# Two expert layers of a hybrid transformer kernel: all weights and routing weights loaded at once, expert loop unrolled, routing brought forward

## The chip, the cores and the metric

One core of a Trainium2 chip runs the whole program. The metric is the device time of one execution in microseconds (us), lower is better. PE is TensorE (matmuls), DVE is VectorE, ACT is ScalarE, POOL is GpSimd, SP is SyncE, which issues the DMAs here.

## The reference

```python
x = x + attn_a(layernorm(x)); x = x + ffn(layernorm(x))
x = x + attn_b(layernorm(x)); x = x + ffn(layernorm(x))
# x is (2, 1024, 128); ffn has 2 shared and 8 routed experts, HID 256, top 2
def _ffn(x, w1, w2, w3):
    return jax.nn.silu(x @ w1.T) * (x @ w3.T) @ w2.T
logits = xf @ router_w.T + expert_bias
rw, sel = top_k(logits, 2); rw = softmax(rw)
combine = einsum('tk,tke->te', rw, one_hot(sel, 8))
out = sum over e of combine[:, e, None] * _ffn(xf, w1[e], w2[e], w3[e])  + the shared experts
```

Every expert is computed for all 2048 tokens and weighed by its routing weight, which is zero for most tokens.

## The kernel before, in words

The program is attention A, an expert layer (`e1`), attention B, and a second expert layer (`e2`, same code and same weights). The change touches `experts` alone.

An expert layer starts with a layernorm that leaves the normalised input transposed, split into a rounded high part `xh` and a low part `xl`. In the block beside it (`prepare`) SP loads the weights of the first two experts and POOL splits them into `wh` and `wl` (`split`, lines 745 to 750). Each product is then made of three matmuls (high by low, low by high, high by high).

The layer has ten experts, the two shared ones first, and 2048 tokens in four parts of 512. This text calls one expert's part a **quarter**, 40 in a layer, numbered n, and one half of a hidden layer in a quarter a **step**, 80 in a layer, numbered w. Step w on PE is `up(w)`: six matmuls, three into each of two banks of PSUM. ACT applies Silu (line 879) and later rounds the gated product (`high`, line 883); DVE multiplies (`gate`, line 903) and forms the rest (`low`, line 907). Quarter n on PE ends with `down(n)`: six matmuls (lines 845 to 847). DVE then multiplies the result by the routing weights (`weigh`, line 917, for shared experts by ones that POOL wrote), and POOL adds it to `acc` (line 813). PE runs ahead: it does up(2n+3) and up(2n+4) before down(n). PE may start up(w) when gate(w-2) is done.

Weights and routing weights have two buffers each. SP's list (lines 781 to 795) is in order: after POOL has split expert e, load expert e+2 (384 KB); after the last product of expert e was weighed, load the routing weights of routed expert e (1 MB: one row of 2048 numbers, copied to all 128 partitions from DRAM, in pieces of 512 bytes). For e = 0 that waits for the routing first: logits after the third step, 19 small operations on DVE (`route(s)`, two in each of most steps), an Exp on ACT, a transpose on PE (line 863) and a copy on DVE at step 15 (line 980), then a store to DRAM (line 791). The pairs of experts are a hardware loop; the first and the last pair stand outside it.

At the end PE transposes the 16 tiles of `acc` (line 871), and DVE adds them to `X` (line 991).

Of the kernel before, what the change touches and what calls it, by code (L numbers as in the profile page):

```python
# [4 lines left out]
P = 128  # L5
# [12 lines left out]
C = 512  # L18
# [682 lines left out]
def experts(nc, tag, X, xh, xl, PS, d, ident, cw_dram):  # L701

    WC = 3 * HID
    with ExitStack() as c:
# [7 lines left out]
        G = [sb(f"G{i}", [P, C], f32) for i in range(4)]  # L717
        Gh = [sb(f"Gh{i}", [P, C], f32r) for i in range(4)]
        Gl = [sb(f"Gl{i}", [P, C], f32r) for i in range(4)]
        tmp = [sb(f"tmp{i}", [P, C], f32) for i in range(2)]  # L720
        acc = sb("acc", [P, N], f32)
        h_ready, silu_ready, g_ready, gh_ready, gl_ready, y_ready, tmp_ready, acc_ready, w_hi, w_ready, tr, held = (
            sem(n) for n in ("h_ready", "silu_ready", "g_ready", "gh_ready", "gl_ready", "y_ready", "tmp_ready",
                             "acc_ready", "w_hi", "w_ready", "tr", "held"))
        w_ld = [sem(f"w_ld{j}") for j in range(2)]
        cw_ld = [sem(f"cw_ld{j}") for j in range(2)]
        NI = NX // 2
# [12 lines left out]
            sem(n) for n in ("r_ld", "r_split", "logits", "low_logits", "routed", "exp_ready", "cmb_tr", "cT_ready", "cw_st"))  # L740
        wide = lambda a: a.unsqueeze(2).broadcast_to([P, NT, NE])
        rows = lambda a: a.unsqueeze(1).broadcast_to([P, NT, NE])
        DIF, CMB = 12, 18

        def split(pool, e, i, j):
            pool.wait_ge(w_ld[j], 16 * (i + 1))
            hold(pool, held)
            nc.gpsimd.tensor_copy(wh[j][:, :], raw[j][:, :]).then_inc(w_hi, 1)  # L748
            pool.wait_ge(w_hi, e + 1)
            nc.gpsimd.tensor_tensor(wl[j][:, :], raw[j][:, :], wh[j][:, :], ALU.subtract).then_inc(w_ready, 1)  # L750

        def prepare(block):
            @block.sync
            def _(sp):
                for j in range(2):
                    sp.dma_start(raw[j][:, :], d["f_w"][j]).then_inc(w_ld[j], 16)
                sp.dma_start(rw[:, :], d["router"]).then_inc(r_ld, 16)
                sp.dma_start(bias[:, :], d["ebias"].broadcast_to([P, NE])).then_inc(r_ld, 16)
                sp.dma_start(rank[:, :], d["rank"].broadcast_to([P, NE])).then_inc(r_ld, 16)

            @block.gpsimd
            def _(pool):
                split(pool, 0, 0, 0)
# [4 lines left out]
                split(pool, 1, 0, 1)  # L768
# [4 lines left out]
        def each_pair(eng, body):  # L773
            body(0, True, False)
            with eng.Fori(1, NI - 1) as i:
                body(i, False, False)
            body(NI - 1, False, True)

        @block.sync
        def _(sp):  # L780
            def body(i, first, last):
                if last:
                    return
                for j in range(2):
                    e = i * 2 + j
                    sp.wait_ge(w_ready, e + 1)
                    sp.dma_start(raw[j][:, :], d["f_w"][e + 2]).then_inc(w_ld[j], 16)
                    if first and j == 0:
                        sp.wait_ge(cT_ready, 1)

                        sp.dma_start(cw_dram.rearrange("t e p -> (t e) p"), cT[:, :]).then_inc(cw_st, 16)
                        sp.wait_ge(cw_st, 16)
                    sp.wait_ge(tmp_ready, e * 4 + 4)
                    sp.dma_start(cw[j][:, :].rearrange("p (t q) -> p t q", q=P),
                                 cw_dram[:, e, :].unsqueeze(0).broadcast_to([P, NT, P])).then_inc(cw_ld[j], 16)
            each_pair(sp, body)

        @block.gpsimd
        def _(pool):
            for j in range(2):  # L800
                nc.gpsimd.memset(cw[j][:, :], 1.0).then_inc(cw_ld[j], 16)

            def body(i, first, last):
                for j in range(2):
                    for t in range(4):
                        n = i * 8 + j * 4 + t
                        a = acc[:, t * C:(t + 1) * C]
                        pool.wait_ge(tmp_ready, n + 1)
                        if first and j == 0:
                            nc.gpsimd.tensor_copy(a, tmp[t % 2][:, :]).then_inc(acc_ready, 1)  # L810
                        else:
                            pool.wait_ge(acc_ready, n - 3)
                            nc.gpsimd.tensor_tensor(a, a, tmp[t % 2][:, :], ALU.add).then_inc(acc_ready, 1)  # L813
                    if not last:

                        split(pool, i * 2 + j + 2, i + 1, j)
            each_pair(pool, body)

        @block.tensor
        def _(pe):  # L820
            def up(i, w):

                j, t, hh = (w // 8) % 2, (w // 2) % 4, w % 2
                if w % 8 == 0:
                    pe.wait_ge(w_ready, i * 2 + w // 8 + 1)
                if not (isinstance(i, int) and i == 0 and w < 2):
                    pe.wait_ge(g_ready, i * 16 + w - 1)
                x = slice(t * C, (t + 1) * C)
                for bk, col in ((hh, hh * P), (2 + hh, HID + hh * P)):
                    cs = slice(col, col + P)  # L830
                    nc.tensor.matmul(PS[:, bk, :], wh[j][:, cs], xl[:, x], start=True, stop=False)  # L831
                    nc.tensor.matmul(PS[:, bk, :], wl[j][:, cs], xh[:, x], start=False, stop=False)  # L832
                    ins = nc.tensor.matmul(PS[:, bk, :], wh[j][:, cs], xh[:, x], start=False, stop=True)  # L833
                ins.then_inc(h_ready, 1)

            def down(i, first, n):

                j, t = n // 4, n % 4
                pe.wait_ge(gl_ready, i * 16 + 2 * n + 2)
                if not first or n >= 2:  # L840
                    pe.wait_ge(tmp_ready, i * 8 + n - 1)
                for hh in range(2):
                    cs = slice(2 * HID + hh * P, 2 * HID + hh * P + P)
                    s = (2 * n + hh) % 4
                    nc.tensor.matmul(PS[:, 4 + n % 2, :], wh[j][:, cs], Gl[s][:, :], start=hh == 0, stop=False)  # L845
                    nc.tensor.matmul(PS[:, 4 + n % 2, :], wl[j][:, cs], Gh[s][:, :], start=False, stop=False)  # L846
                    ins = nc.tensor.matmul(PS[:, 4 + n % 2, :], wh[j][:, cs], Gh[s][:, :], start=False, stop=hh == 1)  # L847
                ins.then_inc(y_ready, 1)

            for w in range(3):  # L850
                up(0, w)
            for t in range(NT):
                o = PS[:, 6, t * 2 * NE:(t + 1) * 2 * NE]
                x = slice(t * P, (t + 1) * P)
                nc.tensor.matmul(o, xl[:, x], rwp[:, :], start=True, stop=False)
                ins = nc.tensor.matmul(o, xh[:, x], rwp[:, :], start=False, stop=True)
            ins.then_inc(logits, 1)

            def body(i, first, last):
                for n in range(8):  # L860
                    if first and n == 6:
                        pe.wait_ge(routed, CMB + 1)
                        nc.tensor.transpose(PS[:, 7, 0:P], flat(cmb), ident[:, :]).then_inc(cmb_tr, 1)
                    for w in (2 * n + 3, 2 * n + 4):
                        if not last or w < 16:
                            up(i, w)
                    down(i, first, n)
            each_pair(pe, body)
            pe.wait_ge(acc_ready, 4 * NX)
            for t in range(NT):  # L870
                ins = nc.tensor.transpose(PS[:, t // 4, (t % 4) * P:(t % 4 + 1) * P], acc[:, t * P:(t + 1) * P], ident[:, :])  # L871
                if t % 4 == 3:
                    ins.then_inc(tr, 1)

        @block.scalar
        def _(act):
            def silu(i, w):
                act.wait_ge(h_ready, i * 16 + w + 1)
                nc.scalar.activation(sl[w % 4][:, :], PS[:, w % 2, :], ACT.Silu).then_inc(silu_ready, 1)  # L879

            def high(i, w):
                act.wait_ge(g_ready, i * 16 + w + 1)
                nc.scalar.activation(Gh[w % 4][:, :], G[w % 4][:, :], ACT.Copy).then_inc(gh_ready, 1)

# [564 lines left out]
```

## Time and profile before

| | |
|---|---|
| median of 3 runs | 1688.87 us (1688.76 to 1691.67) |
| the profiled execution, its own time | 1689.69 us |
| its span | 1687.8 us |
| first expert layer, from the first matmul on | 393.2 to 583.6 us |
| second expert layer | 1487.1 to 1682.1 us |
| PE / DVE / ACT / POOL busy, whole span | 90% / 81% / 58% / 31% |

Times inside the profile count from the start of its span. The busy shares are means over four different stages; the two expert layers take some 23% of the span.

### The profile page before, as it was taken

To read this page: it belongs to the slowest core of one execution; us is meant where nothing else is said; L and a number is where in the kernel's file an instruction comes from. 1 tells how busy PE (TensorE), PEld (TensorE's weight loads), DVE (VectorE), ACT (ScalarE), POOL (GpSimd) and SP (SyncE) were. 2 spreads that over 40 slices of the span, in tenths; PEclk is the share of its full clock that TensorE was granted. 3 is DMA by queue.
4 is the path that set the end of the run, shared out by engine and by line. 5 is a ranking of instruction groups with operands and counts; after the bars stand their busy time and mean duration, and the time that the engine had idled before them with its cause. 6 is when DMAs were issued, how large, how long until landed. Compare 5 with 4: busy or idle time off the path is not lost. (4 is left out here: it accounts for less than half of the span.)

```text
span 1687.8 us, 26397 instructions
## 1 busy us (share of the span) xinstructions
PE 1514.8 (90%) x8338; PEld 1206.9 (72%) x8338; DVE 1360.0 (81%) x2220; ACT 982.4 (58%) x1690; POOL 522.8 (31%) x485
## 2 busy tenths in 40 slices
PE   4289999977799786999999999999999999787997
PEld 3145556546688554888888888888888888665886
DVE  6287777636798835999999999999999999766886
ACT  2045555554355344777777777777777777443553
POOL 4402211122354432233332233332233330013543
PEclk9599999997999987999999999999999999888999
DMA  3600100000344364343223343223343223003374
GB/s 108 183 1 22 36 20 20 1 20 11 61 88 89 79 238 106 76 88 83 54 50 86 76 87 80 56 51 79 83 87 77 56 54 75 20 10 70 78 84 60
DMA packets 81001, 113.82 MB, mean 67 GB/s; under 512 B 6834, under 2 KB 59058, under 8 KB 80819
## 3 DMA queue, kind: packets, MB, share of 16 engines
q1 hardware_dynamic: 80082, 109.98, 29.1%
q10 hardware_dynamic: 864, 3.15, 0.6%
q8 instruction: 31, 0.51, 0.1%
q14 instruction: 24, 0.19, 0.0%
HBM read 46.86 MB, written 15.86 MB: 37 GB/s over the span
## 5 line engine op out<-in xcount | busy, mean ns | idle before, releaser
L242 ACT ACTIVATE ab_PTh<-PS 128x512 fp32r<-128x512 f32 x512 | 278.7, 596 | 213.5 <-PE PS L196 213.5
L248 DVE TENSOR_TENSOR ab_PTl<-PS,ab_PTh 128x512 fp32r<-128x512 f32 x512 | 329.4, 685 | 30.1 <-ACT ab_PTh L242 19.6
L222 DVE TENSOR_REDUCE ab_nmax<-PS 128x1 f32<-128x1024 f32 x256 | 311.0, 1215 | 30.7 <-PE PS L184 30.7
L228 ACT ACTIVATE ab_probs<-PS,ab_nmax 128x1024 f32<-128x1024 f32 x256 | 286.7, 1120 | 2.6 <-DVE ab_nmax L222 2.6
L196 PE MATMUL PS<-ident,ab_probs 128*128 128x128 f32 x2048 | 266.5, 273 | 0.1
L196 PEld LDWEIGHTS PS<-ident,ab_probs 128*128 128x128 f32 x2048 | 237.6, 141 | 27.9 <-issue 1.1
L182 PE MATMUL PS<-ab_K,ab_QS 128*128 128x512 f32 x512 | 224.0, 438 | 13.3 <-PEq L1130 12.4
L659 DVE TENSOR_REDUCE pa_NMP<-PS 128x4 f32<-128x512 f32 x288 | 176.4, 683 | 64.9 <-PE PS L539 64.2
L184 PE MATMUL PS<-ab_K,ab_QS 128*128 128x512 f32 x512 | 202.3, 395 | 0.0
L213 PE MATMUL PS<-ab_PTl,ab_V 128*128 128x512 f32 x512 | 201.9, 394 | 0.0
L213 PE MATMUL PS<-ab_PTh,ab_V 128*128 128x512 f32 x512 | 200.5, 392 | 0.8 <-ACT ab_OT L258 0.8
L1097 POOL TENSOR_TENSOR ab_T<-ab_T 128x1024 f32<-128x1024 f32 x32 | 78.8, 2464 | 391.3 <-DVE ab_T L1085 391.3
L630 ACT ACTIVATE ca_PT<-PS 128x1024 f32<-128x1024 f32 (+1 forms) x192 | 149.0, 810 | 83.4 <-PE PS L570 81.7
L879 ACT ACTIVATE e_sl<-PS 128x512 f32<-128x512 f32 x160 | 95.8, 598 | 161.2 <-PE PS L833 161.2
L903 DVE TENSOR_TENSOR e_G<-e_sl,PS 128x512 f32<-128x512 f32 x160 | 109.1, 682 | 54.9 <-ACT e_sl L879 53.9
L831 PE MATMUL PS<-xl,e_wh 128*128 128x512 f32 x320 | 130.9, 409 | 24.9 <-DVE e_G L903 19.1
L907 DVE TENSOR_TENSOR e_Gl<-e_G,e_Gh 128x512 fp32r<-128x512 f32 x160 | 144.7, 904 | 0.2
L813 POOL TENSOR_TENSOR e_acc<-e_acc,e_tmp 128x512 f32<-128x512 f32 x72 | 94.4, 1312 | 138.0 <-DVE e_tmp L917 135.6
L643 POOL TENSOR_SCALAR_AFFINE_SELECT ca_PT<-ca_PT 128x256 f32<-128x256 f32 x128 | 52.0, 407 | 256.8 <-ACT ca_PT L630 254.3
L832 PE MATMUL PS<-xh,e_wl 128*128 128x512 f32 x320 | 128.2, 401 | 0.0
L833 PE MATMUL PS<-xh,e_wh 128*128 128x512 f32 x320 | 128.0, 400 | 0.0
L182 PEld LDWEIGHTS PS<-ab_K,ab_QS 128*128 128x128 f32 x512 | 97.7, 191 | 25.0 <-issue 12.8
(188 smaller groups left out, 2668.8 us busy)
## 6 DMA issues: line engine op xcount, KB each, us to landing
e_cw<-cw SPq DMA_DIRECT2D x16, 1024.0 KB, 16.2
ab_K<-ab_rh SPq DMA_DIRECT2D x64, 256.0 KB, 5.0
ab_K<-ab_T SPq DMA_DIRECT2D x64, 256.0 KB, 5.1
ab_QS<-ab_rh SPq DMA_DIRECT2D x32, 256.0 KB, 3.0
ab_QS<-ab_T SPq DMA_DIRECT2D x32, 256.0 KB, 3.7
ab_VS<-v_b SPq DMA_DIRECT2D x16, 512.0 KB, 4.2
e_raw<-in_f_w SPq DMA_DIRECT2D x20, 384.0 KB, 16.2
v_b<-ab_probs SPq DMA_DIRECT2D x8, 512.0 KB, 2.6
```

Source lines behind the costliest of these rows:

```text
L182: ins = nc.tensor.matmul(out, q, K1[j][:, h * C:h * C + n], start=True, stop=causal and not last)
L184: ins = nc.tensor.matmul(out, q, K2[j][:, h * C:h * C + n], start=False, stop=True)
L196: ins = nc.tensor.transpose(PS[:, TB[m % PL0], (kt - a) * P:(kt - a + 1) * P], prob[k % 2][:, kt * P:(kt + 1) * P], ident[:, :])
L213: ins = nc.tensor.matmul(PS[0:vm, 6, q0:C], V[j][:, kt, :], part[:, kt, q0:C], start=kt == 0 and part is PTh[g], stop=kt == nk - 1 and par ...
L222: nc.vector.tensor_reduce(nmax[:, k % 4:k % 4 + 1], src, AX.X, ALU.max, negate=True).then_inc(A.max_ready, 1)
L228: nc.scalar.activation(prob[k % 2][:, 0:w], flat(bank(k))[:, 0:w], ACT.Exp, bias=nmax[:, k % 4:k % 4 + 1], scale=1.0, **kw).then_inc(A.p_r ...
L242: nc.scalar.activation(part(k, PTh, a, b), src(m, a, b), ACT.Copy).then_inc(A.ph_ready, 1)
L248: nc.vector.tensor_tensor(part(k, PTl, a, b), src(m, a, b), part(k, PTh, a, b), ALU.subtract).then_inc(A.pl_ready, 1)
L630: nc.scalar.activation(PT[t % NPB][:, :, off:C], PS[:, bk:bk + 2, off:C], ACT.Exp).then_inc(p_ready, 1)
L659: nc.vector.tensor_reduce(NMP[G % 2][:, :, qt, kt:kt + 1], o4, AX.X, ALU.max, negate=True).then_inc(m_free, 1)
L831: nc.tensor.matmul(PS[:, bk, :], wh[j][:, cs], xl[:, x], start=True, stop=False)
L907: nc.vector.tensor_tensor(Gl[w % 4][:, :], G[w % 4][:, :], Gh[w % 4][:, :], ALU.subtract).then_inc(gl_ready, 1)
```

## The change

In `experts`, the loop over pairs is written out. One buffer `W` holds the weights of all ten experts, loaded beside the layernorm; `wh` and `wl` have three buffers. One buffer `cw` holds the routing weights of all eight routed experts. They are loaded in one run of eight DMAs after the store, and their arrivals are counted on four semaphores: expert 0 alone, expert 1 alone, 2 to 4 together, 5 to 7 together (`cw_part`). The results of the shared experts are copied or added by DVE straight into `Y` with no weights and no POOL. Routing steps are three at a time in steps 1 to 5, 7 and 8; the Exp stands after step 6; the transpose stands ahead of up(14), into the bank that up(14) will use, and PE waits for DVE's copy of it. The final transposes wait for one part of the tokens at a time.

The core of the diff, where removed lines that are printed above are left out:

```diff
-        raw = [sb(f"raw{j}", [P, WC], f32) for j in range(2)]
-        wh = [sb(f"wh{j}", [P, WC], f32r) for j in range(2)]
-        wl = [sb(f"wl{j}", [P, WC], f32r) for j in range(2)]
-        cw = [sb(f"cw{j}", [P, N], f32) for j in range(2)]
+        W = sb("W", [P, NX, WC], f32)
+        wh = [sb(f"wh{j}", [P, WC], f32r) for j in range(WBUF)]
+        wl = [sb(f"wl{j}", [P, WC], f32r) for j in range(WBUF)]
+        cw = sb("cw", [P, NE, N], f32)
...
+        cw_part = lambda e: min(e, 1 + (e + 1) // 3)
...
-        def split(pool, e, i, j):
-            pool.wait_ge(w_ld[j], 16 * (i + 1))
...
+        TURN = 14
+        def split(pool, i):
+            j = i % WBUF
+            pool.wait_ge(w_ld[min(i, 2)], 16 if i < 2 else 16 * (NX - 2))
+            if i >= WBUF:
+                pool.wait_ge(y_done, 4 * (i - WBUF) + 4)
+            nc.gpsimd.tensor_copy(wh[j][:, :], W[:, i, :]).then_inc(w_hi, 1)
+            pool.wait_ge(w_hi, i + 1)
+            nc.gpsimd.tensor_tensor(wl[j][:, :], W[:, i, :], wh[j][:, :], ALU.subtract).then_inc(w_ready, 1)
...
+                for i in range(1, NX):
+                    sp.dma_start(W[:, i, :], d["f_w"][i]).then_inc(w_ld[min(i, 2)], 16)
...
+            sp.wait_ge(cT_ready, 1)
+            sp.dma_start(cw_dram.rearrange("t e p -> (t e) p"), cT[:, :]).then_inc(cw_st, 16)
+            sp.wait_ge(cw_st, 16)
+            for i in range(NE):
+                sp.dma_start(cw[:, i, :].rearrange("p (t q) -> p t q", q=P),
+                             cw_dram[:, i, :].unsqueeze(0).broadcast_to([P, NT, P])).then_inc(cw_ld[cw_part(i)], 16)
...
+            split(pool, 2)
+            split(pool, 3)
+            for n in range(4 * SH, NQ):
+                y = Y[:, n % 4 * C:(n % 4 + 1) * C]
+                pool.wait_ge(y_taken, n + 1)
+                if n >= 4 * SH + 4:
+                    pool.wait_ge(y_out, n - 4 * SH - 3)
+                nc.gpsimd.tensor_tensor(y, y, tmp[n % 4][:, :], ALU.add).then_inc(y_out, 1)
+                if n % 4 == 0 and n // 4 + 2 < NX:
+                    split(pool, n // 4 + 2)
...
+                if w == TURN:
+                    pe.wait_ge(routed, CMB + 1)
+                    nc.tensor.transpose(PS[:, hh, 0:P], flat(cmb), ident[:, :]).then_inc(cmb_tr, 1)
+                    pe.wait_ge(cT_ready, 1)
...
+            up(0)
+            up(1)
+            pe.wait_ge(r_split, 2)
...
             ins.then_inc(logits, 1)
...
+            for w in range(2, AHEAD):
+                up(w)
+            for n in range(NQ):
+                for w in (2 * n + AHEAD, 2 * n + AHEAD + 1):
+                    if w < NW:
+                        up(w)
+                down(n)
+            for t in range(4):
+                pe.wait_ge(y_out, NQ - 4 * SH - 3 + t)
+                for a in range(4):
+                    col = t * C + a * P
+                    ins = nc.tensor.transpose(PS[:, t, a * P:(a + 1) * P], Y[:, col:col + P], ident[:, :])
+                ins.then_inc(tr, 1)
...
+            for w in range(NW):
+                act.wait_ge(h_ready, w + 1)
+                if w >= 4:
+                    act.wait_ge(g_ready, w - 3)
                 nc.scalar.activation(sl[w % 4][:, :], PS[:, w % 2, :], ACT.Silu).then_inc(silu_ready, 1)
...
+                if w > 0:
+                    high(w - 1)
+                if w == 6:
+                    act.wait_ge(routed, DIF + 1)
+                    nc.scalar.activation(e, dif, ACT.Exp).then_inc(exp_ready, 1)
+            high(NW - 1)
...
+            def take(n):
+                x, t = n // 4, n % 4
+                y, o = Y[:, t * C:(t + 1) * C], PS[:, 4 + n % 2, :]
+                dve.wait_ge(y_done, n + 1)
+                if x == 0:
+                    ins = nc.vector.tensor_copy(y, o)
+                elif x < SH:
+                    dve.wait_ge(y_taken, n - 3)
+                    ins = tt(y, y, o, ALU.add)
+                else:
+                    if t == 0:
+                        e = x - SH
+                        dve.wait_ge(cw_ld[cw_part(e)], 16 * sum(cw_part(i) == cw_part(e) for i in range(NE)))
+                    if n >= 4 * SH + 4:
+                        dve.wait_ge(y_out, n - 4 * SH - 3)
+                    ins = tt(tmp[n % 4][:, :], o, cw[:, x - SH, t * C:(t + 1) * C], ALU.mult)
+                ins.then_inc(y_taken, 1)
+            def low(w):
+                dve.wait_ge(gh_ready, w + 1)
+                tt(Gl[w % GBUF][:, :], G[w % GBUF][:, :], Gh[w % GBUF][:, :], ALU.subtract).then_inc(gl_ready, 1)
+            gate(0)
+            for w in range(NW):
+                if w + 1 < NW:
+                    gate(w + 1)
+                low(w)
+                if w >= 3 and w % 2 == 1:
+                    take((w - 3) // 2)
+                if 1 <= w <= 5:
+                    for s in range(3 * w - 3, min(3 * w, DIF + 1)):
+                        route(s)
+                if w in (7, 8):
+                    for s in range(13 + 3 * (w - 7), 16 + 3 * (w - 7)):
+                        route(s)
+                if w == TURN - 3:
+                    dve.wait_ge(cmb_tr, 1)
+                    nc.vector.tensor_copy(cT[:, :], PS[:, TURN % 2, 0:P]).then_inc(cT_ready, 1)
+            take(NQ - 1)
+            for t in range(4):
+                dve.wait_ge(tr, t + 1)
+                x = flat(X[:, 4 * t:4 * t + 4, :])
+                nc.vector.tensor_tensor(x, x, PS[:, t, :], ALU.add)
```

## Rows read from the trace of the kernel before

**Rows 1.** The head of the page.
```profile
span 1687.8 us, 26397 instructions
```
**Rows 2.** Windows over the two expert layers: length, busy time of each engine (instructions), granted clock, DMA share, GB/s.
```profile
393.20:578.50 185.30, 173.57 (x753) 140.62 (x753) 148.53 (x221) 93.91 (x164) 77.53 (x57) 0.97 0.32 63
...
1487.10:1682.40 195.30, 179.16 (x769) 145.39 (x769) 148.18 (x225) 93.74 (x164) 78.46 (x58) 0.94 0.40 60
```
**Rows 3.** Timeline of PE, first layer: start, duration, instruction, idle before and releaser.
```profile
405.92 0.39 PE L845 MATMUL PS<-e_Gl,e_wh 128*128 128x512 f32 x1
...
410.00 0.39 PE L845 MATMUL PS<-e_Gl,e_wh 128*128 128x512 f32 x1
...
422.32 0.50 PE L831 MATMUL PS<-xl,e_wh 128*128 128x512 f32 x1 [1.29 <-DVE e_G L903]
...
433.56 0.39 PE L845 MATMUL PS<-e_Gl,e_wh 128*128 128x512 f32 x1
```
**Rows 4.** The same timeline at its longest wait, 447 to 460 us.
```profile
455.70 0.80 PE L831 MATMUL PS<-xl,e_wh 128*128 128x512 f32 x1 [8.38 <-DVE e_G L903]
...
459.38 0.39 PE L833 MATMUL PS<-xh,e_wh 128*128 128x512 f32 x1
```
**Rows 5.** Timeline of DVE around the same wait.
```profile
436.19 0.28 DVE L980 COPY e_cT<-PS 128x128 f32<-128x128 f32 x1
...
443.23 0.68 DVE L907 TENSOR_TENSOR e_Gl<-e_G,e_Gh 128x512 fp32r<-128x512 f32 x1
454.36 0.69 DVE L917 TENSOR_TENSOR e_tmp<-PS,e_cw 128x512 f32<-128x512 f32 x1 [10.45 <-DMA e_cw<-cw]
454.97 0.68 DVE L903 TENSOR_TENSOR e_G<-e_sl,PS 128x512 f32<-128x512 f32 x1
```
**Rows 6.** Timeline of SP's DMA issues (start, time that the issue held SP).
```profile
375.94 0.85 SPq L756 DMA_DIRECT2D e_raw<-in_f_w  x2
...
436.50 0.34 SPq L791 DMA_DIRECT2D cw<-e_cT  x1
438.05 0.38 SPq L794 DMA_DIRECT2D e_cw<-cw  x1
...
443.90 2.03 SPq L794 DMA_DIRECT2D e_cw<-cw  x1
```
**Rows 7.** Source view of line 794: time from issue to landing, 16 transfers.
```profile
DMA to landing us min/median/max: 15.1/16.2/23.3
```
**Rows 8.** DMA issues by line: KB each, median us to landing.
```profile
out<-X SPq DMA_DIRECT2D x1, 1024.0 KB, 5.1
```
**Rows 9.** Windows of all engines, columns as in rows 2: last are DMA share, GB/s.
```profile
440.00:452.00 12.00, 7.32 (x33) 5.72 (x31) 3.52 (x6) 3.95 (x7) 1.29 (x1) 1.00 0.58 74
453.00:455.00 2.00, 0.00 (x0) 0.00 (x0) 0.64 (x2) 0.00 (x0) 0.00 (x0) 0.50 0.91 302
...
1535.00:1547.00 12.00, 7.32 (x33) 5.72 (x31) 3.49 (x6) 3.95 (x7) 1.29 (x1) 0.90 0.63 80
```
**Rows 10.** Timeline of PE, second layer, its two long waits.
```profile
1549.73 0.79 PE L831 MATMUL PS<-xl,e_wh 128*128 128x512 f32 x1 [7.42 <-DVE e_G L903]
...
1555.12 0.79 PE L831 MATMUL PS<-xl,e_wh 128*128 128x512 f32 x1 [2.46 <-POOL e_wl L750]
```
**Rows 11.** Timeline of ACT and DVE while the routing runs.
```profile
418.13 1.28 ACT L894 ACT_TABLE_LOAD   x1
...
426.56 1.74 DVE L907 TENSOR_TENSOR e_Gl<-e_G,e_Gh 128x512 fp32r<-128x512 f32 x1
```
**Rows 12.** Groups by line: one of the routing's DVE operations (busy, mean ns).
```profile
L927 DVE TENSOR_TENSOR e_cand<-e_eq,e_rank 128x128 f32<-128x128 f32 x4 | 1.2, 292 | 0.1
```
**Rows 13.** Timeline at the end of either layer.
```profile
580.39 1.97 PE L871 MATMUL PS<-ident,e_acc 128*128 128x128 f32 x16 [2.12 <-POOL e_acc L813]
581.09 2.48 DVE L991 TENSOR_TENSOR X<-X,PS 128x512 f32<-128x512 f32 x4 [2.09 <-PE PS L871]
...
1677.81 3.60 PE L871 MATMUL PS<-ident,e_acc 128*128 128x128 f32 x16 [2.13 <-POOL e_acc L813]
```

More of the change, by code:

```diff
@@ L754, in _ @@
             def _(sp):
-                for j in range(2):
-                    sp.dma_start(raw[j][:, :], d["f_w"][j]).then_inc(w_ld[j], 16)
+                sp.dma_start(W[:, 0, :], d["f_w"][0]).then_inc(w_ld[0], 16)
                 sp.dma_start(rw[:, :], d["router"]).then_inc(r_ld, 16)
@@ L780, in _ @@
         def _(sp):
[L781 to L795, printed above, removed]
@@ L803, in body @@
[L803 to L816, printed above, removed]
@@ L834, in up @@
+                    nc.tensor.matmul(PS[:, bk, :], low[:, cs], xh[:, ts], start=False, stop=False)
+                    ins = nc.tensor.matmul(PS[:, bk, :], high[:, cs], xh[:, ts], start=False, stop=True)
                 ins.then_inc(h_ready, 1)
[L836 to L841, printed above, removed]
-                for hh in range(2):
[L843 to L848, printed above, removed]
@@ L850, in _, with down @@
-            for w in range(3):
-                up(0, w)
+            def down(n):
+                x, t = n // 4, n % 4
+                pe.wait_ge(gl_ready, 2 * n + 2)
+                if n == 0:
+                    pe.wait_ge(routed, 1)
+                if n >= 2:
+                    pe.wait_ge(y_taken, n - 1)
+                for hh in range(2):
+                    s, col = (2 * n + hh) % GBUF, 2 * HID + hh * P
+                    high, low = wh[x % WBUF][:, col:col + P], wl[x % WBUF][:, col:col + P]
+                    nc.tensor.matmul(PS[:, 4 + n % 2, :], high, Gl[s][:, :], start=hh == 0, stop=False)
+                    nc.tensor.matmul(PS[:, 4 + n % 2, :], low, Gh[s][:, :], start=False, stop=False)
+                    ins = nc.tensor.matmul(PS[:, 4 + n % 2, :], high, Gh[s][:, :], start=False, stop=hh == 1)
+                ins.then_inc(y_done, 1)
@@ L857, in _ @@
             ins.then_inc(logits, 1)
[L859 to L868, printed above, removed]
@@ L881, in high @@
-            def high(i, w):
-                act.wait_ge(g_ready, i * 16 + w + 1)
-                nc.scalar.activation(Gh[w % 4][:, :], G[w % 4][:, :], ACT.Copy).then_inc(gh_ready, 1)
-            silu(0, 0)
-            def body(i, first, last):
-                for w in range(16):
-                    if not last or w < 15:
-                        silu(i, w + 1)
-                    high(i, w)
-                    if first and w == 8:
-                        act.wait_ge(routed, DIF + 1)
-                        nc.scalar.activation(e, dif, ACT.Exp).then_inc(exp_ready, 1)
@@ L963, in route @@
                 ins.then_inc(routed, 1)
-            gate(0, 0)
-            def body(i, first, last):
-                for w in range(16):
-                    if not last or w < 15:
-                        gate(i, w + 1)
-                    low(i, w)
-                    if first and 1 <= w <= 7:
-                        for s in range(2 * w - 2, min(2 * w, DIF + 1)):
-                            route(s)
-                    if first and 9 <= w <= 11:
-                        for s in range(2 * w - 5, 2 * w - 3):
-                            route(s)
-                    if first and w == 15:
-                        dve.wait_ge(cmb_tr, 1)
-                        nc.vector.tensor_copy(cT[:, :], PS[:, 7, 0:P]).then_inc(cT_ready, 1)
-                    if w % 2 == 1 and w >= 3:
-                        weigh(i, w // 2 - 1, first and w <= 5)
-                    elif w == 1 and not first:
-                        weigh(i - 1, 7, False)
-                if last:
-                    weigh(i, 7, False)
@@ L987, in _ @@
-            each_pair(dve, body)
-            for g in range(4):
-                dve.wait_ge(tr, g + 1)
-                x = flat(X[:, 4 * g:4 * g + 4, :])
-                nc.vector.tensor_tensor(x, x, PS[:, g, :], ALU.add)
+            def take(n):
+                x, t = n // 4, n % 4
+                y, o = Y[:, t * C:(t + 1) * C], PS[:, 4 + n % 2, :]
[13 more added lines that the diff above has]
+                ins.then_inc(y_taken, 1)
```

101 lines of the change are left out of this document (38 added, 63 removed).

## The prediction

> **What bounds the kernel now.** I read the page first: one core, a span of 1687.8 us [rows 1]; the profiled execution took 1689.7, 0.8 over the median of the runs. The change touches only the expert layers, so I took the windows over them [rows 2]: in 185.3 and 195.3 us PE is busy 173.6 and 179.2, so PE sets the pace, and only its idle and half-clock time can be won. DVE is second, 148.5 and 148.2. The PE timeline gives the pace: a quarter (two `up`, one `down`, 18 matmuls) takes 4.08 us, from 405.92 to 410.00 [rows 3]. Forty quarters are 163 us.
>
> Next the waits. One stands out in each layer. PE idles 8.38 us until 455.70, and the next eight matmuls take 3.68 us instead of 1.82, until 459.38 [rows 4]: the granted clock had fallen to 0.50, the lower of its two levels [rows 9], which costs another 1.9. Its releaser is DVE's `gate`, but DVE itself had stood 10.45 us in `weigh` for a DMA into `cw` [rows 5]. The list of DMA issues shows why: `cT` was copied at 436.19, stored at 436.50, and the 1 MB of routing weights of expert 0 issued at 438.05 [rows 5, 6]; they landed just before 454.36, 16.3 us later, while DVE had been ready since 443.91, the end of its `low` [rows 5]. So the present stall is a late start of a slow transfer. In the second layer the same wait is 7.42, and a second one of 2.46 follows because weights queued behind routing weights came late [rows 10].
>
> The transfer is slow in itself. All 16 take 15.1 to 23.3 us to land, median 16.2 [rows 7]. While they run the DMA engines move 74 and 80 GB/s; the weights behind them go at 302 [rows 9]. A store of the same 1 MB in pieces of 512 bytes takes 5.1 [rows 8]. When two were queued, issued at 438.05 and 443.90, the second landed 23.3 after its issue [rows 6, 7], at 467.2: 29.2 for the two with 768 KB of weights. So a transfer behind another adds 12.9 (29.2 less 16.3) and doesn't overlap with it. 1.049 MB at 74 to 80 GB/s makes 14.2 to 13.1. I take 13.4 each.
>
> **The change, part by part.** I follow the first layer's clock.
>
> Routing brought forward. Before, from 405.92 to 433.56 six quarters took 27.64 us instead of 24.5 [rows 3], so 3.1 are already lost there, 1.3 of it at 422.32, behind ACT's two table loads of 1.28 around the Exp [rows 11]. After, a step costs DVE gate and low, 0.60 each from start to start (454.36 to 454.97 [rows 5]), and half a take, 1.5 in all, against 2.04 for PE. Three routing operations at about 0.32 (292 ns [rows 12] and the handover) make it 2.45: 0.4 over, for five steps, 2.0 in all; DVE's lead takes up part, I take 1.2 as seen by PE. The Exp costs 1.3 as before. The second batch meets POOL's split of expert 3: 1.3. PE's new wait for the copy of `cT` is transpose, copy and two handovers, 0.9. Logits one step earlier are the same 32 matmuls and move gate(2) by nothing that PE sees: 0.2. Sum 4.9 against 3.1: +1.8 us. Bounds: -1 (every present loss but the Exp vanishes, and the lead covers the rest), +5 (all of the 19 operations, some 7 us, uncovered but 2).
>
> In that list the split's price rests on a row: a `low` that meets POOL takes 1.74 us instead of 0.68 [rows 11, 5]. The Trainium skill (SBUF — State Buffer, on who interferes with whom) says that a DVE operation with two SBUF inputs and a GpSimd operation take a port pair in turn, whole instructions at a time; by that rule each meeting costs up to POOL's instruction, and the trace agrees.
>
> Routing weights. The copy of `cT` moves from step 15 to step 11, four steps or 8.2 us earlier, and 1.8 later by the above: 429.8. The first load follows by 1.86 (436.19 to 438.05 [rows 5, 6]), at 431.6. Expert 0 lands 15.1 to 16.3 later, 446.7 to 447.9; DVE wants it at 443.9 + 1.8 = 445.7. DVE's wait of at most 2.2 meets PE's lead: a wait of 10.45 on DVE was 8.5 lost on PE (8.38 idle and the handover), so 2.0 are free. Cost 0.1. The present stall goes: -8.5; the half-clock stretch stays, behind the next stall.
>
> Expert 1 lands at 461 and is wanted at 445.7 + 16.3 = 462.0: nothing. Expert 2 is wanted at 478.3, but the wait of its group is for experts 2, 3 and 4, the fifth transfer: 431.6 + 15.1 + 4 x 13.4 = 500.3. DVE stands 22 us, PE 20. This is the main term, +20. Lower bound: what two queued transfers leave when the weights between are taken off, 12.5 each and 13.8 for the first, lands at 495.4: PE 15. Upper: 14.2 each and 16.3 for the first, 504.7: 24.5. The last group lands at 500.3 + 3 x 13.4 = 540.5 and is wanted twelve quarters after 500.3, at 549.3: nothing, with 8.8 spare.
>
> Weights at once. Ten loads of 384 KB from the layer's start; at the 302 GB/s of the rows [rows 9] 13 us, within the 17 of the layernorm (375.9 to 393.2 in the first layer [rows 6, 2]). Expert 2 is first needed seven quarters later; nothing on the path, and nothing if it took twice that. It does take the weights out of the queue between routing weights, so the second layer's wait goes: 2.46 idle, 0.2 handover and nine matmuls at 0.2 too much, -4.5 [rows 10]. POOL splits experts behind the first addition of each, six quarters ahead of need: 24 us of cover.
>
> Shared experts without POOL: eight products less to add and two fills less; POOL is busy 77.5 of 185 [rows 2], cost and gain nothing, since DVE still spends one operation on each. If DVE's copy were dearer than its product (0.68), its spare time in these quarters is 1.1 us each. The loop's ends show no idle time on PE, so unrolling takes and gives nothing.
>
> The end. Now 16 transposes and four additions follow POOL's last addition: 580.39 to 583.57 in the first layer, and at half clock 3.60 for the transposes alone in the second [rows 13]. Then four transposes and one addition: -1.8 and -2.4.
>
> Sum, first layer: 1.8 + 0.1 + 20 - 8.5 - 1.8 = +11.6. Second: 1.8 + 0.1 + 20 - 7.6 - 4.5 - 2.4 = +7.4. Together +19, so the profiled execution goes from 1689.7 to 1708.7, and the median to 1708.
>
> **Rivals.** (A) Queued transfers run faster. If something other than the source bounds one transfer alone, eight in a row could use the DMA engines, which are busy only 58% of the time under it [rows 9], and the store shows 1 MB in 5.1 [rows 8]. If each added 8.4 or less, nothing would wait: both stalls go with the half-clock stretch behind them, first layer 1.9 - 8.5 - 1.9 - 1.8 = -10.3, second 1.9 - 7.6 - 1.9 - 4.5 - 2.4 = -14.5: 1664. Against it: two in a row did not. The sign turns at 11.0 for each transfer behind the first. The Trainium skill (DMA: Bandwidth & Descriptors, Bandwidth) has 1 MB at 341 GB/s, some 3 us, and advises large batches; by that rule, as an estimate, five would land in about 15 us and this rival holds. The 74 GB/s of the rows speak against it here. The same page (latency and other measured facts) tells of copies that fall to half of their rate at row pitches that are large powers of two; the pitch between pieces is 4 KB here, which no run so far varies.
>
> (B) The transfers are in between, 10 to 12 each: PE's stall is 6 to 14 per layer, 1681 to 1697, around no change.
>
> (C) Each takes its single median of 16.2: the fifth lands at 431.6 + 81 = 512.6, PE loses 32 per layer, 1732. Speaks for it that eight transfers stand with nothing else in the queue only here; against it that the second of two came faster. Above 16.3 each the last group would be late too.
>
> (D) The routing costs its upper bound of 5 per layer, the rest as forecast: 1714.
>
> **How the numbers follow.** Forecast, with D in its range: 0.75; A 0.13; B 0.07; C 0.05. The likeliest case's own range is 2 x 15 and -1 of routing to 2 x 24.5 and +5: 1692 to 1724. To leave out no more than 2 in 10 I take 1688 to 1722, which leaves out A, C and a little of the others. Faster than 1685.5 (0.2%, about what a measurement of this kernel can tell from no change): A and a third of B, 0.16. Within 0.2%: 0.04. Slower: 0.80.
>
> **What the next profile would show.** In each layer a DVE wait of about 22 us for the DMA into `cw`, at 478 in the first, with PE idle 20; no wait at 444 over 3 us; the eight loads at some 75 GB/s for about 107 us, seven tenths of the layer's rest; POOL's split never waited for; four transposes at the end. Wrong would be: a DMA rate above 100 GB/s while the eight run (A), a PE loss above 3 us from 400 to 430 beyond today's (D), a second long wait at 549 (C).

## The result, and the profile after

| | before | after |
|---|---|---|
| median | 1688.9 us (4 runs) | 1677.1 us (1675.5 to 1681.8, 4 runs) |
| span of the profiled execution | 1687.8 us | 1679.4 us |

The ratio is 0.9936, 95% interval 0.9914 to 0.9958: 12 us faster, where 19 slower was forecast. The profiled execution after is the slowest of its four (1681.8).

Head of the page after and its two DMA rows that matter (KB each, median us to landing), against [rows 1] and a median of 16.2 [rows 7].

```profile
span 1679.4 us, 26245 instructions
...
e_cw<-cw SPq DMA_DIRECT2D x16, 1024.0 KB, 24.9
...
e_W<-in_f_w SPq DMA_DIRECT2D x20, 384.0 KB, 6.1
```

Timeline of SP's issues after, against [rows 6].

```profile
378.41 4.60 SPq L762 DMA_DIRECT2D e_W<-in_f_w  x9
432.22 0.33 SPq L779 DMA_DIRECT2D cw<-e_cT  x1
433.80 60.42 SPq L782 DMA_DIRECT2D e_cw<-cw  x8
...
1523.50 66.46 SPq L782 DMA_DIRECT2D e_cw<-cw  x8
```

The first routing weights leave at 433.80 instead of 438.05: 39.7 us after the layer's first matmul instead of 44.8. Eight transfers go into the queue in a row, and SP is held for 60 and 66 us while it takes them.

Timeline of DVE after, the first `weigh` of routed expert 0 and that of expert 2, in either layer, against [rows 5].

```profile
448.88 0.69 DVE L948 TENSOR_TENSOR e_tmp<-PS,e_cw 128x512 f32<-128x512 f32 x1 [0.77 <-DMA e_cw<-cw]
...
483.95 0.69 DVE L948 TENSOR_TENSOR e_tmp<-PS,e_cw 128x512 f32<-128x512 f32 x1 [2.80 <-issue]
...
1539.01 0.69 DVE L948 TENSOR_TENSOR e_tmp<-PS,e_cw 128x512 f32<-128x512 f32 x1 [2.94 <-DMA e_cw<-cw]
...
1578.94 0.69 DVE L948 TENSOR_TENSOR e_tmp<-PS,e_cw 128x512 f32<-128x512 f32 x1 [8.49 <-issue]
```

These four rows carry the result. In the first layer the wait of 10.45 [rows 5] is down to 0.77; in the second layer the one at the same place is 2.94. The group's wait stands where the forecast put it, at expert 2, but is 2.80 and 8.49 instead of 22. The releaser is printed as "issue"; that it is the group's semaphore is shown by experiment 6. The fifth transfer therefore landed at 483.95 and 1578.94. Counted from the first landing, each of the four behind it added (483.95 - 448.88) / 4 = 8.8 in the first layer and (1578.94 - 1539.01) / 4 = 10.0 in the second.

Timeline of PE after at the same places: the end of the routing, then the wait behind the group's, against [rows 4, 10].

```profile
394.13 0.77 PE L814 MATMUL PS<-xl,e_wh 128*128 128x512 f32 x1 [1.96 <-PEq L71]
...
420.58 0.50 PE L814 MATMUL PS<-xl,e_wh 128*128 128x512 f32 x1 [1.07 <-DVE e_G L885]
...
432.24 0.50 PE L814 MATMUL PS<-xl,e_wh 128*128 128x512 f32 x1 [0.67 <-DVE e_cT L970]
...
440.54 0.39 PE L814 MATMUL PS<-xl,e_wh 128*128 128x512 f32 x1
...
485.29 0.50 PE L814 MATMUL PS<-xl,e_wh 128*128 128x512 f32 x1 [0.97 <-DVE e_G L885]
...
1540.35 0.50 PE L814 MATMUL PS<-xl,e_wh 128*128 128x512 f32 x1 [0.80 <-DVE e_G L885]
...
1580.28 0.80 PE L814 MATMUL PS<-xl,e_wh 128*128 128x512 f32 x1 [6.35 <-DVE e_G L885]
```

A DVE wait of 2.80 cost PE 0.97 (and 0.34 more at 487.29), and one of 8.49 cost 6.35: about 2 us of lead, as the forecast assumed.

Windows over all engines while the eight transfers run, first and second layer, columns as in [rows 2]; the last two are DMA share and GB/s, against [rows 9].

```profile
436.00:448.00 12.00, 12.00 (x54) 9.95 (x53) 9.28 (x15) 6.70 (x12) 0.00 (x0) 1.00 0.55 82
448.00:484.00 36.00, 36.00 (x160) 29.58 (x158) 29.95 (x42) 19.66 (x35) 17.15 (x12) 1.00 0.67 128
...
1524.00:1536.00 12.00, 12.00 (x55) 9.93 (x54) 9.28 (x15) 6.70 (x12) 0.00 (x0) 1.00 0.81 72
1536.00:1578.00 42.00, 36.77 (x160) 29.49 (x158) 28.86 (x41) 19.71 (x35) 17.73 (x12) 0.99 0.68 114
```

The first transfer runs at the old 72 to 82 GB/s, and then the rate rises to 114 to 128 with no work between that would explain it. This is the number that the forecast had wrong. The DMA share doesn't tell the two rates apart: it is 0.55 and 0.81 at 82 and 72 GB/s, 0.67 and 0.68 at 128 and 114.

The end of the second layer after, PE and DVE, against [rows 13].

```profile
1672.28 0.66 PE L854 MATMUL PS<-ident,e_Y 128*128 128x128 f32 x4 [0.82 <-POOL e_Y L794]
...
1672.97 0.69 DVE L975 TENSOR_TENSOR X<-X,PS 128x512 f32<-128x512 f32 x1 [0.31 <-PE PS L854]
```

Four transposes and one addition follow POOL's last addition, where sixteen and four did.

### The profile page after: what moved, and what is told of

Same layout as the page of the kernel before. It is cut to its first block and busy times, and to the rows that moved or that the text cites. A ratio compares the mean times of both kernels' runs of the same rounds, so it can differ in the third digit from the quotient of the medians.

```text
span 1679.4 us, 26245 instructions
## 1 busy us (share of the span) xinstructions
PE 1515.5 (90%) x8338; PEld 1208.4 (72%) x8338; DVE 1356.6 (81%) x2220; ACT 983.6 (59%) x1690; POOL 500.0 (30%) x465
## 2 busy tenths in 40 slices
DMA packets 81011, 113.94 MB, mean 68 GB/s; under 512 B 6833, under 2 KB 59057, under 8 KB 80818
## 5 line engine op out<-in xcount | busy, mean ns | idle before, releaser
L182 PE MATMUL PS<-ab_K,ab_QS 128*128 128x512 f32 x512 | 223.2, 436 | 14.1 <-PEq L1114 12.9
L953 DVE TENSOR_TENSOR e_Gl<-e_G,e_Gh 128x512 fp32r<-128x512 f32 x160 | 140.1, 876 | 0.2
L794 POOL TENSOR_TENSOR e_Y<-e_Y,e_tmp 128x512 f32<-128x512 f32 x64 | 84.2, 1315 | 180.2 <-DVE e_tmp L948 180.2
L182 PEld LDWEIGHTS PS<-ab_K,ab_QS 128*128 128x128 f32 x512 | 97.4, 190 | 25.6 <-issue 13.3
```

Of the source, the lines that this page charges most:

```text
L182: ins = nc.tensor.matmul(out, q, K1[j][:, h * C:h * C + n], start=True, stop=causal and not last)
L953: tt(Gl[w % GBUF][:, :], G[w % GBUF][:, :], Gh[w % GBUF][:, :], ALU.subtract).then_inc(gl_ready, 1)
```

## The experiments

There were twelve runs, of ten kernels: contig and contig_base are one kernel, so are pitch and pitch_timed, and after_base is the changed kernel itself. Each ratio is to the kernel before, timed on the same chip. The first question was why the transfers behind the first came faster: because something in the queue overlaps, or because of where their sources lie.

**1. Rows of one expert laid out together (contig).** `cw_dram` is ordered by expert, so a load reads one run of 8 KB instead of 16 pieces of 512 bytes that are 4 KB apart. The store and the transpose ahead of it follow the new order; nothing else is changed.

```diff
-        cw_dram = [nc.dram_tensor(f"cw{i}", [NT, NE, P], ...
+        cw_dram = [nc.dram_tensor(f"cw{i}", [NE, NT, P], ...
-                sp.dma_start(cw[:, i, :].rearrange("p (t q) -> p t q", q=P),
-                             cw_dram[:, i, :].unsqueeze(0).broadcast_to([P, NT, P])) ...
+                sp.dma_start(cw[:, i, :], cw_dram[i].rearrange("t q -> (t q)").unsqueeze(0).broadcast_to([P, N])) ...
```

> Changed kernel, with the routing weights laid out by expert in DRAM, so that each expert's row of 2048 numbers is one contiguous 8 KB instead of 16 pieces of 512 bytes 4 KB apart; the output is the same. Theory P (the pieces of 512 bytes, read again and again, are what is slow): the eight transfers run at 250 GB/s or more, all of them land within 40 us of the first issue, DVE never waits for a DMA into cw, the two layers lose 1.5 and some 8 us of PE idle less, time about 8 to 12 us below the changed kernel, near 1667. Theory H (every DMA engine reads the same few addresses at once, whatever the piece): the rate stays at 75 to 150 GB/s, the waits at quarter 16 stay, and the time stays at 1675 to 1680.

Measured: 1666.74 us (1666.26 to 1667.2), ratio 0.9868 [0.9852, 0.9884]. Its issues, and its window beside that of after:

```profile
434.41 4.04 SPq L784 DMA_DIRECT2D e_cw<-cw  x8
```

```profile
436.00:448.00 12.00, 12.00 (x55) 9.93 (x54) 9.27 (x15) 6.70 (x12) 0.00 (x0) 1.00 1.00 421
```

421 GB/s instead of 82, SP held for 4 us instead of 60, and no wait for routing weights. So the layout was worth another 10 us. Pieces of 8 KB in place of 512 bytes and the end of the 4 KB pitch came together here, so this run alone doesn't say which of the two was slow.

**2. Other sources (own_rows).** The eight loads read `x` instead of the routing weights, each partition its own addresses (the experts' results are then weighed by wrong numbers).

```diff
-                             cw_dram[:, i, :].unsqueeze(0).broadcast_to([P, NT, P])) ...
+                             d["x"].rearrange("b (t p) e -> p (b t) e", p=P)) ...
```

> Changed kernel, but the eight loads into cw read the input x (16 pieces of 512 bytes per partition, 64 KB apart, each partition its own addresses) instead of the routing weights: the weighting of the routed experts is left out and replaced by numbers of no meaning. Theory H (same addresses for all partitions): with own addresses the rate rises to 200 GB/s or more, the first load lands in 7 us or less instead of 15, and no wait for cw is left. Theory P (size of the piece): rate and landing stay as in the changed kernel, 75 to 150 GB/s, 15 us for the first.

Measured: 1665.72 us, one execution; the loads took 6.2 to 11.9 us to land, 290 GB/s between 436 and 448 us.

```profile
432.21 25.40 SPq L782 DMA_DIRECT2D e_cw<-in_x  x8
```

It says less than it was meant to: the page counts 56436 packets where after has 81011, so these pieces were larger too, and size and place are changed together. It does show that a distance of 64 KB between one partition's pieces is not slow in itself where each partition reads its own.

**3. All loads from one row (one_row).** All eight read expert 0's row (so all experts are weighed by its weights). Pieces, pitch and queue are those of after.

```diff
-                             cw_dram[:, i, :].unsqueeze(0).broadcast_to([P, NT, P])) ...
+                             cw_dram[:, 0, :].unsqueeze(0).broadcast_to([P, NT, P])) ...
```

> Changed kernel, but all eight loads read the row of routed expert 0: the routing weights of experts 1 to 7 are replaced by those of expert 0. Theory D (a queue of transfers speeds up because the DMA engines fall out of step, each at its own piece): as in the changed kernel, 75 GB/s until the first has landed and 120 to 150 after. Theory X (it speeds up because two experts' rows are read at once): 75 GB/s for all eight, the fifth lands 65 us or more after the first issue, and PE loses some 20 us at quarter 16 in each layer.

Measured: 1720.05 us, one execution. Issues, windows, and DVE's waits: for expert 0 in the first layer, then for expert 2 in either layer.

```profile
435.59 84.54 SPq L782 DMA_DIRECT2D e_cw<-cw  x8
```

```profile
436.00:448.00 12.00, 12.00 (x54) 9.95 (x53) 8.99 (x15) 6.46 (x13) 0.00 (x0) 1.00 0.36 74
448.00:484.00 36.00, 35.86 (x159) 29.40 (x158) 30.61 (x43) 19.36 (x35) 17.71 (x12) 1.00 0.47 79
```

```profile
451.52 0.69 DVE L948 TENSOR_TENSOR e_tmp<-PS,e_cw 128x512 f32<-128x512 f32 x1 [1.62 <-DMA e_cw<-cw]
...
504.56 0.69 DVE L948 TENSOR_TENSOR e_tmp<-PS,e_cw 128x512 f32<-128x512 f32 x1 [21.62 <-issue]
...
1617.02 0.69 DVE L948 TENSOR_TENSOR e_tmp<-PS,e_cw 128x512 f32<-128x512 f32 x1 [25.43 <-issue]
```

This is the forecast come true, in another kernel: the queue stays at 74 to 79 GB/s, each transfer behind the first adds (504.56 - 451.52) / 4 = 13.3, the wait at expert 2 is 21.6 (22 was predicted) and PE stands 19.5. Queueing gives nothing by itself, though the DMA engines are busy only 36 to 47% of the time. The rate rises only where the transfers in flight read rows of different experts.

That isn't the whole of it. The two transfers that the forecast's 12.9 came from also read rows of two experts. But the third was issued only when the second had landed, at 467.2, so while the second ran alone no other was in flight:

```profile
467.31 0.39 SPq L794 DMA_DIRECT2D e_cw<-cw  x1
```

In the changed kernel another always follows, except behind the last. Why its first transfer still takes 15.0 with the others queued behind it stays open.

**4. A pitch of 4.5 KB (pitch, pitch_timed).** A ninth, unused row is put behind the eight of each tile. The pieces are 512 bytes and are copied to all partitions, as in after; they only lie 4.5 KB apart.

```diff
-            sp.dma_start(cw_dram.rearrange("t e p -> (t e) p"), cT[:, :]) ...
+            sp.dma_start(cw_dram[:, 0:NE, :], cT[:, :]) ...
-        cw_dram = [nc.dram_tensor(f"cw{i}", [NT, NE, P], ...
+        cw_dram = [nc.dram_tensor(f"cw{i}", [NT, NE + 1, P], ...
```

> Changed kernel, with a ninth, unused row per token tile in DRAM, so the 16 pieces of an expert's row lie 4.5 KB apart instead of 4 KB; the output is the same. Theory A (the power-of-two pitch makes the pieces fall on the same part of the memory): the first load lands well under 15 us, at a rate above 110 GB/s from the start, and the waits at quarter 16 go. Theories H and P: first load 15 us, rate 75 GB/s at first, as in the changed kernel.

> The same kernel as the look at the 4.5 KB pitch, timed in rounds: pieces of 512 bytes 4.5 KB apart instead of 4 KB, all else as in the changed kernel. Theory (the 4 KB pitch alone makes the transfer slow, and the transfer is all that the change still waits for): 1667 to 1670, 7 to 10 us below the changed kernel, with no DVE wait for routing weights. Rival (the look at 1669.8 was within the scatter, and the slow transfer is not what holds the changed kernel): 1675 to 1679.

Measured: 1669.8 us in pitch, one execution, and 1666.83 us (1663.85 to 1668.62, 4 runs) in pitch_timed, ratio 0.9873 [0.9852, 0.9894], against 1675.34 for the changed kernel on that chip. Source view of the loads and their issues in pitch:

```profile
L782 SPq DMA_DIRECT2D e_cw<-cw x16: 377/3544/4684, 436.4 to 1541.6; - x16
...
DMA to landing us min/median/max: 5.3/10.9/12.4
```

```profile
436.38 24.62 SPq L782 DMA_DIRECT2D e_cw<-cw  x8
```

As many packets of the same size, and the shortest landing falls from 15.0 to 5.3. So neither 512-byte pieces nor one source for all partitions is slow in itself, as theories P and H of contig had it: what made this transfer slow is the 4 KB pitch of pieces that all partitions read. By the Trainium skill (DMA: Bandwidth & Descriptors, Latency and other measured facts) copies slow down at row pitches that are large powers of two, a pad of a few KB gives the rate back, and that aliasing of memory channels is behind it is called an inference there. The run agrees at a pitch far smaller than those it lists, and 512 bytes of pad were enough here. The aliasing itself no run here shows.

**5. Only the layout (before_contig, contig_base).** The layout of experiment 1 in the kernel before, and once more in the changed kernel beside it.

> The kernel BEFORE the change, with only the routing weights laid out by expert in DRAM (each expert's row one contiguous 8 KB); loop, buffers, order of routing and of loads as before; the output is the same. Theory T (the stall of before was the slow transfer, not its late start or the two buffers): the first load lands about 4 us after its issue, before DVE wants it, both long PE waits of the second layer and the one of the first go with their half-clock stretches, 10.4 and 14 us: 1664 to 1667, as fast as the changed kernel with the same layout or faster, so the change itself brings nothing on top. Theory S (the early start and the separate buffers carry the gain): 1675 or more, at least 8 us behind the changed kernel with this layout.

> The changed kernel with the contiguous layout again, as the base for the runs beside it: 1666 to 1668.

Measured: 1666.91 us (1663.74 to 1670.37), ratio 0.9874 [0.9840, 0.9908], and 1665.63 us, 0.9861 [0.9830, 0.9893]. With a fast transfer the whole change under study is worth nothing that these runs can tell: the two layers take 200.1 and 198.2 us in before_contig, 199.2 and 198.7 in contig_base. That is a balance of two sides. The shorter end of each layer stays (1.8 and 2.9 less, below) and the earlier routing costs about as much, as experiment 8 shows.

**6. A wait for each expert (own_waits), with after_base beside it.**

```diff
-        cw_ld = [sem(f"cw_ld{i}") for i in range(4)]
-        cw_part = lambda e: min(e, 1 + (e + 1) // 3)
+        cw_ld = [sem(f"cw_ld{i}") for i in range(NE)]
+        cw_part = lambda e: e
```

> The changed kernel itself, as the base of the three beside it: 1677 on a chip whose kernel before takes 1688, ratio 0.993.

> Only the grouping of the waits is taken away: each routed expert's routing weights have a semaphore of their own. Theory (the remaining loss is the group's wait): at 8.8 to 10 us for each queued transfer expert 2's, the third, lands 15.0 + 2 x 8.8 = 32.6 after the first issue, near 466, and is wanted near 481, and expert 3's and 4's land near 475 and 484 and are wanted 16 and 33 later; so the DVE waits of 2.8 in the first layer and 8.5 in the second go, on PE about 1 and 6.4, with 1.9 of half clock behind the second: some 9 us less than the changed kernel, 1668, close to the 1666.7 with the contiguous rows. Rival (the slow transfers disturb the layer in other ways than through the wait, say by the weights' buffers or DMA traffic): the same waits gone, but the time within 2 us of the changed kernel's 1677.

Measured: after_base 1675.34 us (1672.39 to 1678.59), ratio 0.9921 [0.9902, 0.9940]; own_waits 1668.38 us (1666.8 to 1669.16), ratio 0.9877 [0.9856, 0.9897]. Issues and source view of own_waits:

```profile
434.08 61.46 SPq L782 DMA_DIRECT2D e_cw<-cw  x8
```

```profile
  DVE e_tmp L948: 1.3, 2
...
DMA to landing us min/median/max: 14.8/24.8/30.8
```

The transfers are as slow as before, yet DVE waits for them 1.3 us in both layers together. So the group's semaphore was what the changed kernel still waited for, and dropping it gives 7.0 us, of the 8.5 that the 4.5 KB pitch gives on the same chip. In after_base the two DVE waits at expert 2 were 3.41 and 4.80, so they vary from run to run.

**7. Routing where it was (spread).**

```diff
-        TURN = 14
+        TURN = 18
-                if w == 6:
+                if w == 9:
-                if 1 <= w <= 5:
-                    for s in range(3 * w - 3, min(3 * w, DIF + 1)):
+                if 1 <= w <= 7:
+                    for s in range(2 * w - 2, min(2 * w, DIF + 1)):
```

The second batch moves from steps 7 and 8 to 9, 10 and 11 in the same way.

> The routing stands where it did before (two operations in a step, Exp after step 9, transpose ahead of up(18)), everything else is the changed kernel. Theory (the landing of the fifth transfer sets the time, and bringing the routing forward is what the change's gain rests on): the first load is issued 6 to 8 us later, near 440, and the fifth lands near 490 where it was 484: DVE waits 9 to 11 in the first layer and 14 to 17 in the second, PE loses 6 to 7 more in each, less 1.4 to 3 in each that the denser routing costs: 1677 + 13 - 4 = 1686, 1682 to 1689, no faster than the kernel before or hardly. Rival (the dense routing costs PE as much as it gives, or the queue runs faster when it starts later): 1677 or below.

Measured: 1688.69 us (1684.31 to 1693.23, 12 runs), ratio 0.9997 [0.9984, 1.0011]. Its issues, and its first DVE and PE waits for routing weights:

```profile
439.58 61.50 SPq L782 DMA_DIRECT2D e_cw<-cw  x8
```

```profile
454.39 0.69 DVE L948 TENSOR_TENSOR e_tmp<-PS,e_cw 128x512 f32<-128x512 f32 x1 [8.65 <-DMA e_cw<-cw]
```

```profile
455.73 0.80 PE L814 MATMUL PS<-xl,e_wh 128*128 128x512 f32 x1 [6.52 <-DVE e_G L885]
```

The size was right and the place wrong. Most of the wait stands at expert 0 (8.65, and 9.05 in the second layer), which delays everything behind it, so the group's is only 1.70 and 4.67. All other parts of the change together, without the earlier routing, give nothing that can be told here: the gain rests on the first load leaving earlier, 39.7 us after the layer's first matmul (394.13 to 433.80) against 46.6 (392.99 to 439.58).

**8. The routing's own price (contig_late, contig_best).** Both stand on contig. contig_late puts the logits after the third step again. contig_best also spreads the routing as in experiment 7, and puts the transpose into bank 7, so that PE no longer waits for DVE's copy.

```diff
-                    nc.tensor.transpose(PS[:, hh, 0:P], flat(by_expert), ident[:, :]).then_inc(cmb_tr, 1)
-                    pe.wait_ge(cT_ready, 1)
+                    nc.tensor.transpose(PS[:, 7, 0:P], flat(by_expert), ident[:, :]).then_inc(cmb_tr, 1)
```

> The base with one edit: the 32 small matmuls of the logits stand after the third step, as before the change, instead of after the second. Theory C (the small matmuls do not bring PE's clock up, so that with two steps ahead of them PE runs the next nine matmuls at the lower clock): the granted clock is 1.00 from about 4.4 us after the layer's first matmul instead of 12, 2 us less in each layer, 4 us below the base. Theory N (their place is neutral, the clock rises a fixed time after the first matmul): within 1 us of the base.

> The kernel beside it with the routing also put back to two operations a step, the Exp after step 9 of ACT, the transpose ahead of up(18) into a bank of its own, and PE no longer waiting for the copy of cT. Theory R (bringing the routing forward costs PE 1.2 us a layer, its waits on gate and on the copy): 2 to 3 us below the kernel beside it, about 1660, and no wait for cw since the contiguous loads are fast. Theory E (the early start is needed): a DVE wait for cw of some us at quarter 8, and no gain.

Measured: contig_late 1663.73 us (1661.06 to 1666.95), ratio 0.9843 [0.9810, 0.9875], not to be told from contig_base, and without the 4 us that theory C promised; contig_best 1660.27 us (1656.46 to 1662.52), ratio 0.9820 [0.9787, 0.9853], the fastest of all. From its first matmul at 395.33 to 445 us contig_best has one PE wait of over half a microsecond:

```profile
425.47 0.50 PE L814 MATMUL PS<-xl,e_wh 128*128 128x512 f32 x1 [1.29 <-DVE e_G L883]
```

With a fast transfer the earlier, denser routing only costs. By the layers' lengths in the profiles contig_best is 4.0 and 3.5 us shorter than contig_base (195.2 each against 199.2 and 198.7). Up to 2.1 and 0.4 of that is clock: contig_base ran 4.3 and 0.8 us more of these layers' starts at 0.50, which costs at most half of that time. So the routing's own price is some 2 to 3 us per layer. The medians differ by 5.4, with overlapping intervals. Against before_contig, where the routing stands at the same steps, contig_best is 6.6 us faster (no run of either reaches into the other's range, though the intervals of the ratios overlap a little): that is what the rest of the change is worth once the transfer is fast.

## Why the prediction was wrong

**The step that failed** is "a transfer behind another adds 12.9 (29.2 less 16.3) and doesn't overlap with it ... I take 13.4 each". Measured: 8.8 and 10.0. With the first issue 2.2 later than forecast (0.9 of it because this layer's first matmul starts later, 394.13 against 393.24), the fifth landing came at 483.95 instead of 500.3, and the main term, +20 in each layer, was +1.0 and +6.4 on PE. Together it came out 32.6 us smaller, against the 31 between the forecast sum (+19) and the result (-12); the small misses below nearly cancel. The mean over both layers, 9.4, lies between rival A (8.4 or less) and B (10 to 12), under the 11.0 at which the sign turns.

The 12.9 came from two transfers that the kernel before issued 5.9 us apart, with 768 KB of weights around the second. I read it as a property of the source that a longer queue would keep. The pair couldn't show that: its second transfer had none of its kind behind it. Experiment 3 shows when the queue does keep it (all from one row, 13.3 each), and experiment 4 what lay beneath it. The DMA share of 0.58 on which rival A rested was no sign either way: with one row it was lower still, 0.36 and 0.47, and the rate stayed at 74 to 79. Rival A had 0.13 and rival B 0.07, so the measured size lay where the prediction had put little. The prediction named the 4 KB pitch as a thing that no run varied and gave it no weight in the sum.

**What held.** The group's wait stands at expert 2, and only there; no second wait at 549; PE's lead over a DVE wait is 2 us. The old waits are gone with their sizes (8.5, 7.6 and the second one of 4.5). The weights at once and the unrolling cost nothing that shows. The end: -1.8 and -2.4 were forecast; from the start of the last `down` matmul to the end of the last addition it is 5.7 before and 3.9 after in the first layer; from the start of the last `down` (six matmuls) 8.1 and 5.2 in the second: -1.8 and -2.9.

**What was mis-sized.** Routing forward: +1.8 was forecast. From the first matmul to up(18) took 43.0 before and 46.4 after (394.13 to 440.54) in the first layer, 44.1 and 46.4 in the second: +3.4 and +2.3, inside the bounds. Most of it is clock (last section): in these stretches PE ran 9.2 and 10.2 us at 0.50, where the kernel before ran 4.6 and 6.3, which costs up to 2.3 and 1.9. The prediction had no term for that. The rest, some 1.1 and 0.4, is less than forecast, because another part of the change gives a little here: with the routing at its old steps (spread) the same stretch, less half of the time at 0.50, is 39.6 and 39.7 against 40.8 and 41.0 before. No run separates which part gives this 1.2; the shared experts, which no longer use POOL and which the prediction put at nothing, are one candidate. Routing weights of expert 0: 0.1 forecast, 0 in the first layer and 1.2 in the second (0.80 and a second wait of 0.35).

Summed with these sizes the layers come out at +3.4 + 1.0 - 8.5 - 1.9 (the half-clock stretch went too, as the stall behind it is short) - 1.8 = -7.8, and +2.3 + 1.2 + 6.4 - 7.6 - 4.5 - 2.9 = -5.1. From the first weight load to the first DMA of what follows they measure -6.9 (207.9 to 200.9) and -3.5 (212.7 to 209.2). About 1 and 1.6 us of loss stay unaccounted for, 0.3 of the first being the second short wait at 487.29.

## What to carry to other kernels

When a DMA runs far under the rate of its neighbours, ask for the reason (piece size, one source for all, pitch) before planning around it: the layout alone gave the kernel before 21 us, the whole reordering 12. Don't extend the rate of one or two transfers to a queue of them without a run that has the queue, and don't take a low DMA share for a sign of which way it will go. Don't put transfers with different due times behind one semaphore. Bringing work forward pays only as long as something waits for it; once the transfer was fast, the same routing had to go back.

## What the hardware showed unexpectedly

**Pitch.** The same 1 MB, copied to 128 partitions, first to land: 15.0 us from 512-byte pieces 4 KB apart, 5.3 from the same pieces 4.5 KB apart, 4.6 from one contiguous run of 8 KB. At 4 KB a queue of different experts' rows makes 114 to 128 GB/s, a queue of one expert's row 74 to 79.

**The clock behind small matmuls.** Two-microsecond windows of PE in the first layer, with granted clock as the first number behind the count. After:

```profile
398.00:400.00 2.00, 2.00 (x8) 0.51 0.00 0
400.00:402.00 2.00, 2.00 (x20) 1.00 0.00 0
402.00:404.00 2.00, 2.00 (x15) 0.85 0.00 0
404.00:406.00 2.00, 2.00 (x6) 0.50 0.00 0
406.00:408.00 2.00, 2.00 (x8) 0.80 0.00 0
```

Before:

```profile
404.00:406.00 2.00, 2.00 (x11) 1.00 0.00 0
406.00:408.00 2.00, 2.00 (x11) 1.00 0.00 0
```

The kernel with the 4.5 KB pitch (pitch), where it stayed down for longer:

```profile
404.00:406.00 2.00, 2.00 (x9) 0.50 0.00 0
406.00:408.00 2.00, 2.00 (x6) 0.50 0.00 0
408.00:410.00 2.00, 2.00 (x7) 0.66 0.00 0
```

Behind the 32 matmuls of the logits with 16 columns each (399.4 to 403.3 in the changed kernel), PE never idle, the clock fell to the lower level for 3.4 us there and stayed up in the kernel before. In the second layer it fell for 3.4 us in the kernel before too, and for 6.8 in the changed one. In all the profiles of this case the stretch is absent, 3.4 or 6.8 us long. It varies between executions of one kernel: pitch has 6.8 us in both layers, pitch_timed none in either, and the layers take 199.5 each against 196.7 and 196.4. So it costs some 3 us where it is 6.8 long, and a difference of that size between two single profiles needs no other cause. In contig_late, with the logits where they were, it is 6.8 in both layers (0.50 at 403 to 407 in the first), so that they stand a step earlier isn't the cause. In the four layers of the two kernels with the old loop it was never 6.8, in the 24 others it was so 12 times; four layers are too few to tell whether the change brings it. What decides it stays open.
